# Moving gate rows and output-weight transposes within the first step of a fused AdaLN, RWKV and FFN kernel

## The edit

ScalarE copies the gate rows behind the shifted products in place of ahead of them; the shifted products wait for the first gate product, whose weights lie in the tile that they write. The output-weight copies stand behind the leading part of the v mix (blocks 0 and 1) and behind the normalisation (blocks 2 and 3). TensorE transposes blocks 0 and 1 behind the k product, and blocks 2 and 3 behind the v product. `not behind` is true in the first step alone.

```diff
@@ shifted_products (ScalarE)
+                    if not old and k == 0:
+                        act.wait_ge(gates_in_psum, 1)
                     for c in range(k, k + 2):
                         nc.scalar.activation(y_first[:, c], hT[:, c, 0:ST], ACT.Copy,
...
@@ batch (ScalarE)
                         rstd_of(s + 2)
-                        if not behind:
-                            for g in range(2):
-                                gates_copied(g)
-                            output_weights(0)
-                            output_weights(1)
...
                         shifted_products(s + 1, behind)
+                    if not behind:
+                        for g in range(2):
+                            gates_copied(g)
                     evacuate_r(u + 1, True)
                     if ahead:
                         mix_leading(s + 1, 1)
+                    if not behind:
+                        output_weights(0)
+                        output_weights(1)
                     log_den(u + 1, 1)
                     inverse(u + 1, 1)
+                    if not last:
+                        normalise(s + 2, h)
                     if not behind:
                         output_weights(2)
                         output_weights(3)
-                    if not last:
-                        normalise(s + 2, h)
@@ batch (TensorE)
                         for g in range(2):
                             gates(g)
-                        transpose_output_weights(range(0, 2))
                     if ahead:
                         project(s + 1, 1 - h, 0, u + 2, range(0, 1), True)
                     if behind:
                         out_project(s - 1, b - 1 + h, 1 - h, range(2, 4), ahead)
                     else:
-                        transpose_output_weights(range(2, 4))
+                        transpose_output_weights(range(0, 2))
                     if ahead:
                         project(s + 1, 1 - h, 0, u + 2, range(1, 2), True)
+                    if not behind:
+                        transpose_output_weights(range(2, 4))
```

## The program it belongs to

```python
mod = (silu(c) @ wmod).reshape(8, 6, 1, -1)
sa, ca, ga, sb, cb, gb = (mod[:, i] for i in range(6))
ga = (2 * (ga >= 0) - 1) * maximum(abs(ga), 0.25)      # gb likewise
h = layernorm(x) * (1 + ca) + sa
xx = h shifted by one token
k = (h * mix_k + xx * (1 - mix_k)) @ Wk.T              # v and r likewise
y = sigmoid(r) * wkv(-exp(decay), first, k, v)         # a scan over the tokens
x = x + ga * (y @ Wo.T)
h = layernorm(x) * (1 + cb) + sb
x = x + gb * ffn(h)      # w1, gelu, w2; the rows have weights, there is one product for all experts
```

## The kernel as it stood

| | us |
| --- | --- |
| median of 3 runs (1532.35 to 1534.61) | 1534.52 |
| the profiled execution, its own time | 1533.61 |
| its span in the trace | 1531.8 |
| TensorE matmuls busy in it | 1485.7 (97%) |
| VectorE busy | 1283.0 (84%) |
| ScalarE busy | 965.8 (63%) |
| TensorE busy, window 80 to 100 us | 14.87 of 20 |
| TensorE busy, window 100 to 120 us | 20.00 of 20 |

### Its profile

One profiled execution on the slowest core, in us unless ns is written; L12 is line 12 of the kernel. 1 busy time (PEld: TensorE's weight loads), 2 busy tenths in 40 slices (PEclk: granted clock), 3 DMA queues, 4 the chain that ended last, 5 costly groups with the idle time before them and its releaser, 6 DMA issues.

```text
span 1531.8 us, 18676 instructions
## 1 busy us (share of the span) xinstructions
PE 1485.7 (97%) x6189; PEld 1131.5 (74%) x6189; DVE 1283.0 (84%) x1767; ACT 965.8 (63%) x1341; POOL 115.3 (8%) x116
## 2 busy tenths in 40 slices
PE   6989999999999999999999799999999999999997
PEld 4666677666776677766785578888888888888886
DVE  6989999999999999999968987777777777777777
ACT  5899888998889988998847633333233333333331
POOL 0011101111011110111000000000000000000011
PEclk9999999999999999999989899999999999999999
DMA  8144446544465345653645200000000000000044
GB/s 302 42 108 74 116 104 137 130 69 116 109 137 128 70 110 116 137 103 65 208 91 125 42 14 28 29 27 27 27 27 27 27 24 17 27 27 27 14 91 75
DMA packets 64997, 121.67 MB, mean 79 GB/s; under 512 B 5524, under 2 KB 21928, under 8 KB 64704
## 3 DMA queue, kind: packets, MB, share of 16 engines
q0 software_dynamic: 23200, 51.39, 20.1%
q1 hardware_dynamic: 41760, 69.81, 13.1%
HBM read 68.72 MB, written 37.78 MB: 70 GB/s over the span
## 4 chain that ended last, share of the span: by engine, by line
PE 89%; DVE 6%; ACT 3%; issue 1%; DMA 1%; SPq 0%; DVEq 0%; ACTq 0%
PE misc L1032 14%; PE proj L1009 10%; PE proj L1010 10%; PE proj L1011 10%; PE proj L884 7%; PE proj L886 6%; PE proj L885 6%; PE proj L954 4%; PE proj L955 4%; PE proj L956 4%; PE misc L954 4%; PE misc L956 4%; PE misc L955 4%; PE misc L989 2%; PE misc L1077 1%
## 5 line engine op out<-in xcount | busy, mean ns | idle before, releaser
L1009 PE MATMUL proj<-mix_hi,wT_hi 128*128 128x512 f32 x768 | 315.7, 411 | 6.5 <-DVE mix_lo L1404 6.5
L1011 PE MATMUL proj<-mix_hi,wT_lo 128*128 128x512 f32 x768 | 300.9, 392 | 0.0
L1010 PE MATMUL proj<-mix_lo,wT_hi 128*128 128x512 f32 x768 | 300.8, 392 | 0.0
L606 ACT ACTIVATE hq<-hq 128x512 f32<-128x512 f32 x128 | 80.6, 630 | 282.6 <-DVE hq L1293 147.5
L1032 PE MATMUL misc<-wT,yT 128*128 128x512 f32 x512 | 226.7, 596 | 2.5 <-DVE xres L1478 2.5
L1032 PEld LDWEIGHTS misc<-wT,yT 128*128 128x128 f32 x512 | 97.5, 191 | 114.0 <-issue 111.6
L884 PE MATMUL proj<-xq_hi,w1q_hi 128*128 128x512 f32 x448 | 175.8, 392 | 3.4 <-DVE xq_lo L1272 1.7
L1009 PEld LDWEIGHTS proj<-mix_hi,wT_hi 128*128 128x128 f32 x768 | 145.7, 190 | 41.9 <-DVE mix_lo L1404 8.7
L886 PE MATMUL proj<-xq_hi,w1q_lo 128*128 128x512 f32 x448 | 174.3, 389 | 0.0
L1010 PEld LDWEIGHTS proj<-mix_lo,wT_hi 128*128 128x128 f32 x768 | 145.6, 190 | 34.8 <-issue 6.7
L1011 PEld LDWEIGHTS proj<-mix_hi,wT_lo 128*128 128x128 f32 x768 | 145.2, 189 | 30.8
(11 more groups left out here) (185 smaller groups left out, 2865.8 us busy)
## 6 DMA issues: line engine op xcount, KB each, us to landing
xin<-in_x SPq DMA_DIRECT2D x16, 1024.0 KB, 5.3
num<-state POOLq DMA_DIRECT2D x32, 512.0 KB, 5.5
out<-xres POOLq DMA_DIRECT2D x30, 512.0 KB, 5.6
whole<-y_first POOLq DMA_DIRECT2D x28, 512.0 KB, 4.5
w1q<-in_w SPq DMA_DIRECT2D x32, 256.0 KB, 2.8
w2raw<-in_w SPq DMA_DIRECT2D x16, 512.0 KB, 3.4
y_rest<-out SPq DMA_DIRECT2D x3, 1024.0 KB, 5.6
whole<-in_wmod SPq DMA_DIRECT2D x2, 1024.0 KB, 7.4
```

The source lines that it names most:

```text
L1009: nc.tensor.matmul(proj[m][:, i], hi, mix_hi[:, m, c], start=(c == 0), stop=False)
L1010: nc.tensor.matmul(proj[m][:, i], hi, mix_lo[:, m, c], start=False, stop=False)
L1011: last = nc.tensor.matmul(proj[m][:, i], lo, mix_hi[:, m, c], start=False, stop=(c == CT - 1))
```

## Expected

TensorE, seen without waits for hundreds of us after 100 us, was taken to keep any first-step delay to the end. Being 3.3 us late (0.21%), plus an allowance for a possible low clock, gave 1538.3 us, range 1535.8 to 1541.0 us.

## Timing with the edit

Change in run time: +0.23%.

| us | before | after |
| --- | --- | --- |
| median of 9 runs each | 1533.47 (1531.59 to 1535.11) | 1536.55 (1535.31 to 1538.29) |
| the profiled execution, its own time | 1533.61 | 1537.13 |
| its span in the trace | 1531.8 | 1535.3 |
| TensorE's matmuls busy | 1485.7 | 1486.1 |

The ratio is 1.0023, 95% interval 1.0014 to 1.0031: the change makes the kernel slower by about 3.1 us (the difference of the medians). In the two profiled executions TensorE's busy time is the same within 0.4 us while the span is 3.5 us longer, so the difference is almost all waiting.

The account below looks back on a forecast made before the run.

Parts of the forecast that it names:

- The main cause: First step: ScalarE waits for the second transpose pair behind the v product; hT about 3.5 us later, TensorE 3.3 us late.
- The gain that was set against it: First step: mix_hi begins near 86.4, not 87.73, so the v product starts near 90.2 us, not 91.55.
- a low clock behind the new gap: After TensorE's new 3 us idling for hT, a low granted clock would add about 1.5 us.
- The way to the other side: V product at full clock after a shorter wait, all waits shrink by 1.8 us, near 1536.0 us; within 0.2%: chance 0.36.

## Looking back

### Why the prediction was right

The forecast was 1538.3 us, within 1535.8 to 1541.0; the chances were 0.56 for slower and 0.36 for a time within 0.2% of before. The median measured is 1536.55 us. That it is slower is clear of noise, but the interval of 0.14 to 0.31% lies on both sides of 0.2%, so the runs do not tell which of the two came true.

**What decides.** In the kernel before, TensorE waits for nothing recorded from 100 us on for hundreds of us, so it was said that a delay in the first step would stay to the end. It did: the r product of the first step came 3.24 us later in its stretch, and the median rose by 3.1 us (1533.47 to 1536.55, ratio 1.0023, interval 1.0014 to 1.0031).

**The main cause.** It was said that ScalarE, working in order, would stand at its last two output-weight copies, whose transposes had gone behind the v product, and that the work behind them would start 3.5 us later, down to hT, the copies of transposed activations that make room for TensorE's next transposes. In the trace ScalarE waits 3.68 us there (3.8 was forecast), hT starts 3.2 us later once the traces' offset of 0.91 us is taken off, and TensorE waits 2.83 us for hT, a wait that the kernel before did not have there. Putting that pair of transposes ahead of the v product again, with all else as changed, gave 1532.44 us, ratio 0.9991 to the kernel before (interval 0.9982 to 1.0000). Moving the pair alone, in the kernel before, gave 1538.45 us, ratio 1.0033 (1.0022 to 1.0044). Leaving the pair behind the v product but letting VectorE copy it, so that ScalarE never stands there, gave 1532.53 us, ratio 0.9999 (0.9989 to 1.0009). So the loss is ScalarE's wait in its order, handed on to TensorE through hT; the later gate copies do not make it. TensorE's own new order takes its price: with VectorE copying, the transposes and a wait put 2.02 us between the v product and the next transposes, where before they followed at once. That uses up the earlier start told below, and does not make the loss by itself. The inputs of the r mix_hi copies were there: with the copies on VectorE they started at once behind the normalisation. The Trainium skill, "PSUM — Partial Sum Buffer", section "Engine vs sequencer instructions", says that ScalarE's queue is strictly first in, first out; the trace agrees, with these 3.68 us in which work that was ready stood behind the copies.

**The gain that was set against it.** Taking output-weight and gate copies out of ScalarE's way was to start the v product 1.35 us sooner. It started 1.51 us sooner (18.84 us behind the first gate product instead of 20.35). Alone, with the pair of transposes ahead of the v product, no net gain is shown: the interval 0.9982 to 1.0000 above allows 0 to 2.8 us. In its trace the v product started 1.17 us sooner than before behind the first gate product, and the r product 0.53 us sooner: some went into a slower v product (7.57 us against 7.35), some into a gap of 0.29 us ahead of the transposes that need hT's room, and some into these transposes.

**What was off in size.** The stretch ended up 3.24 us longer, against 3.3 forecast; the v product, kept at 7.35 us, took 7.13. The forecast of 1538.3 us lies 1.75 us above the median measured. Of this, 1.05 us is the starting point (the three runs of before had a median of 1534.52 us, the nine 1533.47), and 0.5 us is what the forecast put on top of 1534.52 + 3.3 for a low clock behind the new gap. That did not come in the profiled execution: from 100 to 112 us the granted clock was 1.00. It can come: with the pair alone moved, in the kernel before, the clock was at 0.50 from 112 to 114 us, behind a wait for hT of the same length (2.82 us), and the transposes and the first four matmuls of the r product took about 1.3 us more than in the changed kernel, near the 1.5 us that the forecast gave the low clock. How often it came in the other runs of the changed kernel is not known. The last 0.2 us is the loss itself, 3.1 us by the medians and not 3.3.

**The way to the other side.** The forecast named a v product at the full clock, which would have cut the loss to 1.5 us. It took a shorter wait ahead of that product for granted, and the wait did not get shorter: TensorE waited 5.17 us there in the changed kernel and 5.13 us before, because the product ahead of it, with no output-weight transposes in front of it any more, started 1.66 us sooner too. Nor did the full clock come: seven of the v product's starts came 0.42 us or more apart, against eight before and 0.23 us later on.

### What to carry to other kernels

When work for one engine is moved into another engine's idle time, look at what the consumer has behind it in its order: a copy that comes cheap to TensorE made ScalarE stand still 3.7 us with urgent work ready behind the copy. Place a transpose so that it ends ahead of the moment when its consumer reaches the copy, or give the copy to an engine whose work behind it can wait, as VectorE's here. An idle stretch ahead of a late product can be the place for such work: with the pair of transposes put there the kernel took 1532.44 us against 1533.13 before, though in its trace the product started 0.34 us later than without them.

### What was not expected of the hardware

The granted clock fell in a stretch without any recorded wait. In the last batch TensorE runs 64 matmuls of 8 columns each (a 128x8 output, the second modulation). The same group of instructions in the kernel before, in the changed one and in the one with VectorE's copies:

```profile
775.40 11.29 PE L1077 MATMUL misc<-siluT,xin 128*128 128x8 f32 x64
```

```profile
779.93 10.18 PE L1080 MATMUL misc<-siluT,xin 128*128 128x8 f32 x64
```

```profile
776.78 8.63 PE L1078 MATMUL misc<-siluT,xin 128*128 128x8 f32 x64
```

The stretches of the kernel before around it (us, the busy times of the five engines as above, then the granted clock, the DMA share and rate):

```profile
760.00:770.00 10.00, 10.00 (x32) 5.63 (x31) 10.00 (x14) 8.71 (x11) 2.44 (x2) 1.00 0.39 63
770.00:780.00 10.00, 10.00 (x59) 9.05 (x57) 8.34 (x11) 8.65 (x13) 1.23 (x1) 0.90 0.69 122
780.00:790.00 10.00, 10.00 (x43) 9.42 (x43) 3.97 (x6) 2.50 (x3) 0.00 (x0) 0.50 0.18 52
```

TensorE counts as busy for 10.00 of each 10 us, yet the clock goes from 1.00 (2.4 GHz) to 0.50 (1.2 GHz), and the group takes 11.29, 10.18 or 8.63 us. The v product, too, took 7.13 us in one execution and 8.42 in another after the same wait of 5.17 us. Single executions of one kernel differ by more than this change is worth: the 24 runs of the kernel before lie between 1529.58 and 1535.52 us. The kernel with VectorE's copies had a span of 1529.3 us in the profile, 2.5 below that of the kernel before, though its first step was 1.6 us longer; its group of 64 took 2.66 us less, which is the larger part of that turn, and the rest was not followed up. Only the medians show that the two are alike. The Trainium skill, "TensorE: Matmul & The Clock Gate", section "What's actually happening", says that the number of slow matmuls at a kernel's start varies between runs of one kernel. The traces here are in line with it for a product behind a wait: the changed kernel and the one with VectorE's copies have the same order on TensorE up to the end of that v product, and 7 of its starts came 0.42 us or more apart in the one and 13 in the other.
